# A vision tower with attention and experts: class tokens gathered with 128 rows, and three of four key copies on GpSimd

## The diff under test

`ACT_KEYS` goes from 2 to 1, so that ScalarE makes one key copy of a unit and GpSimd three. `OHcT` gets 128 rows instead of 8; GpSimd sets all of it to zero once at the start, ScalarE still writes its first eight rows, and the matmul over the class slot of `nn` reads all 128 rows. The scheduler's table knows the new split of the key copies, and its offsets are other numbers, so the order of segments on the engines changes too.

```diff
-ACT_KEYS = 2
+ACT_KEYS = 1
...
-    "keys": "act 1.3 | act.projk; pool 1.4 | act.projk",
+    "keys": "act .65 | act.projk; pool 2.1 | act.projk",
...
-SKEW, LAYER, ROUND, FEED = 98.6, -759.3, 963.4, 2886.8
+SKEW, LAYER, ROUND, FEED = -4.7, -562.8, -338.2, 4066.5
...
-        "cls1": -3834, "cls2": -2759, "cls3": -2804, "embed": 761, "ffn0a": 2311, "ffn0b": -1765, "ffn1a": 254,
+        "cls1": -3085, "cls2": -1361, "cls3": -2111, "embed": 389, "ffn0a": 2632, "ffn0b": -1484, "ffn1a": -17,
...
-        OHcT = sb("OHcT", [IMG, SLOTS * D])
+        OHcT = sb("OHcT", [D, SLOTS * D])
...
-        N_SET = 1 + 4 + 2 * STREAMS
+        N_SET = 1 + 5 + 2 * STREAMS
...
-            for z in (qx[0], EX[0], EcT[0], xc[0], *r1, *LC):
+            for z in (qx[0], EX[0], EcT[0], xc[0], OHcT, *r1, *LC):
                 pool.memset(z[:], 0.0).then_inc(set_pool.sem, 1)
...
-                        act.copy(OHcT[:].rearrange("p (i e s) -> p s i e", i=IMG, s=SLOTS)[:, 4 * u:4 * u + 4],
+                        act.copy(OHcT[0:IMG, :].rearrange("p (i e s) -> p s i e", i=IMG, s=SLOTS)[:, 4 * u:4 * u + 4],
...
-                        ins = pe.transpose(ps[:, IMG * i:IMG * (i + 1)], OHcT[:, D * i:D * (i + 1)],
+                        ins = pe.transpose(ps[:, IMG * i:IMG * (i + 1)], OHcT[0:IMG, D * i:D * (i + 1)],
                                            ident[0:IMG, 0:IMG])
...
-                    mm(ps[:, :], nn[h][0:IMG, TILES, :], OHcT[:, 2 * D * t:2 * D * (t + 2)], start=True, stop=False)
+                    mm(ps[:, :], nn[h][:, TILES, :], OHcT[:, 2 * D * t:2 * D * (t + 2)], start=True, stop=False)
```

More of the change, by code:

```diff
@@ L201 @@
     "pe": {
[7 rows of a table removed]
[7 rows of a table added]
     },
     "act": {
[6 rows of a table removed]
[5 rows of a table added]
     },
     "dve": {
[7 rows of a table removed]
[7 rows of a table added]
     },
     "pool": {
-        "cls1": 1114, "clsx": -568, "ffn": 2159, "keys": 994, "norm3": -2016, "sum0": 263, "sum1": -1066,
-        "sum2": -1001, "sum3": 3441,
+        "cls1": 2980, "clsx": -2633, "ffn": 2538, "keys": 703, "norm3": -3537, "sum0": 1380, "sum1": -1121,
+        "sum2": -215, "sum3": 4208,
     },
```

## What the kernel has to compute

```python
# 64 images; each becomes 64 patches of 28x28x3, plus a class token: h is [64, 65, 128], f32
h = (concat(cls, patches @ W.T + b)) * pos_embed
# 4 layers of attention; queries and keys only, 8 heads of 16
x = layernorm(h)
for d in range(4):
    A = softmax(q @ k.T / 4).mean(heads)
    A = where(triu & (A != 0), -inf, A)
    x = ln1(x + softmax(A + pos) @ x)
    x = ln2(x)
    x = ln3(x + relu(x @ W1.T + b1) @ W2.T + b2)
h = h + x
# 16 experts; each takes the 8 tokens of an image with the largest affinity
x = layernorm(h)
gating, index = top_k(softmax(x @ gate).T, 8)
x_e = gelu(x[index] @ w1 + b1) @ w2 + b2
out = h + scatter_add(index, gating * x_e)
```

## Baseline

| | before |
|---|---|
| median of 3 runs | 1139.74 us (1135.14 to 1140.19) |
| profiled execution, its own time | 1137.36 us |
| its span | 1135.4 us |
| TensorE busy with matmuls | 952.7 us, 84% |
| ScalarE busy | 849.2 us, 75% |
| VectorE busy | 833.5 us, 73% |
| GpSimd busy | 428.6 us, 38% |
| mean granted TensorE clock | 0.935 of 2.4 GHz |
| chain that ended last | ScalarE 31%, TensorE 30%, VectorE 30%, GpSimd 3% |

### One profiled run, no edit

One profiled execution on the slowest core, in us unless ns is written; L12 is line 12 of the kernel. 1 busy time (PEld: TensorE's weight loads), 2 busy tenths in 40 slices (PEclk: granted clock), 3 DMA queues, 4 the chain that ended last, 5 costly groups with the idle time before them and its releaser, 6 DMA issues.

```text
span 1135.4 us, 21626 instructions
## 1 busy us (share of the span) xinstructions
PE 952.7 (84%) x6360; PEld 650.5 (57%) x6360; DVE 833.5 (73%) x3059; ACT 849.2 (75%) x3529; POOL 428.6 (38%) x433
## 2 busy tenths in 40 slices
PE   6999999988887788888987887787877887879967
PEld 2444665555555565566744665555555565656736
DVE  0358678688988888995566688688888988887422
ACT  0466778789999989756666776899899999866333
POOL 1123344346555544423122334555446555422000
PEclk9999999999999989999878898899999999979768
DMA  8776442510000000010000000000000000000000
GB/s 291 248 245 216 154 163 59 163 35 2 1 1 1 1 2 1 30 59 1 1 21 1 1 21 1 1 1 1 1 1 1 2 1 1 2 1 1 5 15 20
DMA packets 35307, 50.34 MB, mean 44 GB/s; under 512 B 2040, under 2 KB 33017, under 8 KB 34809
## 3 DMA queue, kind: packets, MB, share of 16 engines
q1 hardware_dynamic: 32312, 42.91, 12.1%
q10 hardware_dynamic: 2880, 6.06, 1.6%
HBM read 46.83 MB, written 2.13 MB: 43 GB/s over the span
## 4 chain that ended last, share of the span: by engine, by line
ACT 31%; PE 30%; DVE 30%; issue 4%; POOL 3%; DMA 1%; ACTq 0%; DVEq 0%; POOLq 0%
ACT P L825 15%; PE pp L1273 6%; DVE st L955 5%; PE ring L1441 4%; DVE nn L1131 4%; DVE A L991 3%; PE ring L1429 3%; ACT hT L876 3%; PE ring L1528 2%; POOL P L677 2%; PE S L1344 2%; ACT xT L742 2%; PE ring L1526 2%; PE ring L1541 2%; DVE mx L1019 2%
## 5 line engine op out<-in xcount | busy, mean ns | idle before, releaser
L825 ACT ACTIVATE P<-S,mx 128x65 f32<-128x65 f32 x1024 | 304.3, 322 | 39.5 <-DVE mx L1019 38.4
L677 POOL TENSOR_TENSOR P<-P,sm 128x520 f32<-128x520 f32 x128 | 135.6, 1060 | 329.5 <-DVE sm L984 328.8
L825 ACT ACTIVATION_READ_ACCUMULATOR P<-S,mx 128x1 f32 x1024 | 218.8, 214 | 0.0
L1429 PE MATMUL ring<-xT,w1s 128*128 128x264 f32 (+1 forms) x512 | 153.0, 422 | 31.8 <-ACT qT L742 20.1
L1441 PE MATMUL ring<-w2s,hT 128*128 128x128 f32 (+1 forms) x1280 | 161.5, 280 | 0.8 <-ACT hT L876 0.8
L991 DVE TENSOR_REDUCE A<-P 128x65 f32<-128x520 f32 x128 | 137.5, 1074 | 28.2 <-POOL P L677 27.3
L1441 PEld LDWEIGHTS ring<-w2s,hT 128*128 128x128 f32 (+1 forms) x1280 | 144.4, 175 | 21.4 <-issue 9.4
L1273 PE MATMUL pp<-pix,wpm 128*128 128x512 f32 x288 | 133.9, 606 | 12.3 <-DMA pix<-x_main 10.1
L1344 PE MATMUL S<-kX,qT 64*64 64x260 f32 x1024 | 88.5, 416 | 57.7 <-ACT P L825 49.1
L1429 PEld LDWEIGHTS ring<-xT,w1s 128*128 128x128 f32 x512 | 93.8, 202 | 68.2 <-ACT qT L742 26.0
L876 ACT ACTIVATE hT<-ring,vec 128x256 f32<-128x256 f32 (+1 forms) x256 | 110.4, 487 | 10.1 <-PE ring L1429 9.9
(11 more groups left out here) (167 smaller groups left out, 1945.6 us busy)
## 6 DMA issues: line engine op xcount, KB each, us to landing
pix<-x_main SPq DMA_DIRECT2D x48, 768.0 KB, 4.5
out<-nn SPq DMA_DIRECT2D x16, 128.0 KB
row<-rows ACTq DMA_DIRECT2D x4, 384.0 KB, 4.6
wpm<-wp_main SPq DMA_DIRECT2D x1, 1152.0 KB
w1s<-w ACTq DMA_DIRECT2D x4, 256.0 KB, 4.9
w2s<-w ACTq DMA_DIRECT2D x4, 256.0 KB, 5.6
ew1s<-ew ACTq DMA_DIRECT2D x1, 1024.0 KB, 5.7
ew2s<-ew ACTq DMA_DIRECT2D x1, 1024.0 KB, 7.0
```

Of the source, the lines that this page charges most:

```text
L677: pool.tensor_tensor(P[g][:], P[g][:], sm[g][:].unsqueeze(2).broadcast_to([D, HEADS, SEQ]), ALU.mult).then_inc(p_mul.sem, 1)
L825: i = act.activation(P[g][:, k, :], S[:, k // 4, SEQ * (k % 4):SEQ * (k % 4 + 1)], ACT.Exp, bias=mx[g][:, k:k + 1], accum_out=sm[g][:, k:k ...
L1429: mm(ps[:, 0:width(j)], w1s[:, l, D * f:D * (f + 1)], zT[h][:, cols(j)], start=True, stop=True).then_inc(J.filled, 1)
```

## A guess before measuring

ScalarE was taken to bound the attention layers, and TensorE at a lower clock the experts. The sum was 1139.7 - 15 - 5 (gather) - 5 (key copies) = 1115 us, range 1099 to 1131 us.

## Timing with the edit

The edit cost 0.74% of the run time.

The changed kernel takes 1145.85 us (median of 6 runs, 1143.55 to 1147.39) against 1137.86 us for the kernel before beside it: 1.0074 times as long, with an interval of 1.0047 to 1.0101. It is slower, outside the predicted range.

The account below looks back on a forecast made before the run.

Parts of the forecast that it names:

- The wide gather: Class-token gather before the experts: 128 rows instead of 8 keep TensorE's clock up, 15 us at the end, 5 us earlier.
- the block that the forecast took as its model: Gather, gate logits and 32 expert matmuls of one stream: 5.5 us saved if 128 rows keep the clock up.
- Where that gain falls: Three expert blocks at the program's end save about 15 us; four middle blocks, overlapping attention, save 5 us of 22.
- The key copies: Attention layers, 32 units: one copy each moves from full ScalarE (23 us in all) to GpSimd, net gain 5 us.
- The new orders: Order of segments on the engines: counted as nothing, with some spread.
- The forecast's strongest rival: Idle time lowers the clock as before; longer key chain delays 32 units 0.7 us each, half of 22 us shows: 1150 us.

## Afterwards

### Why the prediction was wrong

The main cause first. The changed kernel is 8 us slower (1145.85 against 1137.86 us), although the wider gather gained 19 us, because its new orders put GpSimd's second ffn instruction (the addition of a row to `nn`) and its class-token product just ahead of two short VectorE steps of norm3, `nm` over 5 elements and two `nn` over 128. VectorE is held up until each GpSimd instruction ends, about 1.7 us in each steady unit (1.10 and 1.40 us instead of 0.17 and 0.61), and those steps stand on the chain. With nothing changed but a wait that starts the GpSimd pair after the VectorE steps, the kernel took 1119.11 us instead of 1145.85 us.

**The wide gather: right in mechanism and in its sum of 20 us.** The forecast was that 8-row matmuls bring the granted clock down and 128 rows keep it up, worth 15 us at the end and 5 us in the middle. With the rows alone and all orders kept, the kernel took 1118.01 us against 1137.07 us, 19.1 us less. In the block that the forecast took as its model, with 1.31 us of idle time ahead of it in both kernels, the clock stayed at 1.00 instead of falling to 0.50, and the stretch from the gather to the end of the 32 expert matmuls went from 16.3 to 10.2 us, a gain of 6.2 us where 5.5 was predicted.

The Trainium skill, TensorE: Matmul & The Clock Gate, Part 1, says that the clock is set by how busy TensorE has been recently. This case's trace does not agree with that as it stands: in the kernel before TensorE was 100% busy from 1049 to 1062 us and its clock was 0.50, after two matmuls with 8 rows.

**Where that gain falls: off.** The forecast counted 15 us at the end and 5 us before. In the profiled executions, which lie 16.5 us apart, 8.2 us were won by the start of the last score matmul (at 979.6 us with the rows alone, 987.8 us before) and 8.3 us after it. With the rows alone widened, TensorE idles ahead of the gather in the last two streams, and the clock is at 0.50 there as well; and right after the block that was saved the clock fell at 1051 us, so that the next 32 expert matmuls took 5.99 us instead of 3.84.

**The key copies: wrong in sign.** The forecast was a net gain of 5 us, because ScalarE was taken to be full and GpSimd to have time to spare. With the old orders kept, moving one copy cost 5.3 us (1123.27 against 1118.01 us). In the new orders the copies come after another GpSimd product, and all three stand between the keys and the scores, 2.04 us in a row on the chain; there the move cost 15.7 us (1145.85 against 1130.14 us). ScalarE was the busiest engine, 179 of 200 us, but the units hang on a chain through all the engines, and 20 us less of ScalarE's work bought nothing that shows. The third copy does two kinds of harm: it comes 0.7 us later to the scores, whose wait for GpSimd's copies grew from 7.5 to 23.1 us with the old orders, and it holds up VectorE, which was busy 12.8 us more with the same instructions. Which of them costs how much is open. So is what the move costs in the new orders once the GpSimd wait is there: two and two copies were not run with it.

**The new orders: the step that failed.** The forecast counted them as nothing, with some spread, and gave no reason. With rows and key copies equal they cost 22.6 us (1145.85 against 1123.27 us), and with two copies on each engine 12.1 us (1130.14 against 1118.01 us). The sum that was forecast, minus 20 for the gather, minus 5 for the keys and 0 for the orders, was in fact 1137.1 - 19.1 + 5.3 + 22.6 = 1145.9 us; each of these terms is the distance from one run to the next, so they must add up. The forecast's strongest rival, 1150 us, came near the number in part by another way: it had the clock fall at the gather as before, which it did not do in the block above, and half of a longer key chain, which did cost time; it said nothing of the orders.

**Low clock in the layers: in part a consequence.** The changed kernel spends about 143 us at the lower clock (low time), hardly less than the 149 before, though the experts lost much of theirs: outside the experts (up to 480 us and from 640 to 980 us of the span) it rose from about 43 to 78 us. TensorE waits 2.50 us for VectorE there, at the point where VectorE was held up. With the GpSimd wait added that wait is 0.74 us and low time outside the experts 51 us. But with two copies on each engine and the long wait kept (2.52 us) low time there is 55 us, so the wait alone does not bring the clock down; what the clock itself cost is not separated.

### What to carry to other kernels

An order is a cost of its own: two engines with the same instructions and the same waits can lose 2% by when they run, so look in the trace for a tiny instruction with the duration of a large one of another engine, and see whether both end together. An engine that is 39% busy is not free: what counts is whether its next instruction runs just when a neighbour on the chain has a step that it holds up, and a wait that holds it back can be a gain. Here it gave back 26.7 us. Before moving work from a full engine, count the time that the move adds between two engines, unit by unit, against the chain.

### What the runs showed of the hardware

GpSimd holds up VectorE by whole instructions. An instruction of VectorE over 5 elements took 0.15 to 0.17 us alone and 1.10 to 1.12 us when GpSimd's 1.54 us product was running, and ended within 0.02 us of it in the unit shown; all 23 of its 32 instances in the changed kernel that took over 0.5 us ended 0.02 to 0.03 us after a GpSimd instruction. The instructions that grew are a `SCALAR_TENSOR_TENSOR` with two inputs from SBUF and a `TENSOR_SCALAR` from SBUF to SBUF. The reductions (1074 and 1072 ns) and the batch statistics (269 and 265 ns) kept their durations. The Trainium skill, SBUF — State Buffer, Who interferes with whom, says that a VectorE instruction with two SBUF inputs reads the second through a port that it shares with GpSimd, that `tensor_scalar` can enter a mode that takes the shared pair of ports, and that whoever issues first keeps the pair for the whole instruction while the other is blocked. By that rule both `nm` and `nn` would wait; the traces agree: in the unit shown `nm` ended at 812.06 us and GpSimd's product at 812.04, the first `nn` at 813.13 us and GpSimd's next product at 813.05, and the reductions did not grow. No run here shows which port it was.

The granted clock fell in two kinds of place: after matmuls with 8 rows, to 0.50 while TensorE was 100% busy from 1049 to 1062 us, and, in the run with the rows alone widened, in stretches in which TensorE mostly idled, as at 1068 us. In the block that was followed, the first was removed by widening the operand with zeros, which cost the matmul next to nothing: 587 ns at the least with 8 rows and 592 ns with 128.
